# Mean-pooled embeddings and a projection: a table of operations, nine weight chunks on chip, a ring of twelve rows

### Which function is being tuned?

```
valid = ids < 12500                                  # ids: 512 users x 200, int32, drawn from 35 to 109961
emb   = emb_table[where(valid, ids, 0)] * valid      # emb_table: 12500 x 512, f32
mean  = emb.sum(axis=1) / max(valid.sum(axis=1), 1)  # 512 x 512
out   = mean @ proj_w + proj_b                       # proj_w: 512 x 12500, f32; out: 512 x 12500, f32
```

### Which lines change?

Nearly the whole program is written anew; the arithmetic of a projection stays. The order of the 100 projections is now a table (`VISITS`): each entry is a chunk and the tiles that are multiplied with it. `plan` makes of it the loads of weights (46, against 45 before) and the list `work`. Nine chunks are on chip (`RING = 9`); `w_lo` takes the place in SBUF of `w_raw`, so a load waits until the last projection of the chunk nine loads earlier is done. Gathered rows go through one ring of 12, for all tiles; tile 0 has 32 rows, all summed on TensorE, and the others 36, summed on VectorE into PSUM. More than these are handled in loops at the end of each tile. The diagonals are made on ScalarE. The constants (`ramp`, `ident`) are made on VectorE instead of by iota on GpSimd, and the memset of the bias parts is gone from GpSimd. For the first 20 entries the bias is still a matmul; for the 80 projections after them a DMA spreads the bias row over the partitions and ScalarE copies it into the PSUM bank (`seed`) before the matmuls add to it. All results are copied out by ScalarE, and SyncE issues the stores.

```diff
-RING = 5
...
+FIRST_ROWS = 32
+LATER_ROWS = 36
+ALL_ROWS = FIRST_ROWS + (TILES - 1) * LATER_ROWS
+RING = 9
+ROW_RING = 12
+BANKS = 4
+OUTS = 4
+SPREADS = 3
+DIAGONALS = 16
+ALONE = 20
+VISITS = (
+    [(c, (0,)) for c in range(ALONE)]
+    + [(c, (1,)) for c in range(ALONE - RING, ALONE)]
+    + [(c, (0, 1)) for c in range(ALONE, CHUNKS)]
+    + [(c, (2,)) for c in range(CHUNKS - RING, CHUNKS)]
+    + [(c, (1, 2)) for c in range(5)]
+    + [(c, (3,)) for c in (21, 22, 23, 24, 0, 1, 2, 3, 4)]
+    + [v for n in range(5) for v in ((5 + n, (1, 2, 3)), (ALONE - 4 + n, (3,)))]
+    + [(10, (1, 2, 3))]
+    + [(c, (2, 3)) for c in range(11, 16)]
+)
+HIGH_LAG = 3
+LOW_LAG = 11
+TURN_LEAD = 2
...
+def plan():
+    loads, work, at = [], [], {}
+    for entry, (c, tiles) in enumerate(VISITS):
+        if c not in at or at[c] < len(loads) - RING:
+            at[c] = len(loads)
+            loads.append(c)
+        work += [(at[c], q, entry) for q in tiles]
+    assert sorted((loads[v], q) for v, q, _ in work) == [(c, q) for c in range(CHUNKS) for q in range(TILES)]
+    return loads, work
...
+    spreads = [e for e in range(len(VISITS)) if e >= ALONE]
+    seeds = {n: i for i, n in enumerate(n for n, w in enumerate(work) if w[2] >= ALONE)}
+    seeds_by = {s: max(i for n, i in seeds.items() if work[n][2] == e) + 1 for s, e in enumerate(spreads)}
+    none = float(1 << 24)
...
+        w_hi = sb("w_hi", [P, RING, depth, chunk], F32R)
+        with nc.sbuf_tensor("w_raw", [P, RING, depth, chunk], F32) as w_raw:
+            pass
+        w_lo = sb("w_lo", [P, RING, depth, chunk], F32R)
...
+            def load(v):
+                if v >= RING:
+                    sp.wait_ge(projected, last[v - RING] + 1)
+                sp.dma_start(w_raw[:, v % RING], w_view[:, :, columns(loads[v])]).then_inc(w_landed[v % RING], 16)
...
+            def spread(s):
+                if s == 0:
+                    sp.wait_ge(rows_summed, FIRST_ROWS)
+                    sp.wait_ge(bias_rounded, 2)
+                if s >= SPREADS:
+                    sp.wait_ge(seeded, seeds_by[s - SPREADS])
+                c = VISITS[spreads[s]][0]
+                sp.dma_start(bias_wide[:, s % SPREADS, :], bias_line[:, columns(c)].partition_broadcast(P)
+                             ).then_inc(spread_landed[s % SPREADS], 16)
...
+            def gather(n, q, k):
+                if n >= ROW_RING:
+                    before = n - ROW_RING
+                    if before < FIRST_ROWS:
+                        pool.wait_ge(rows_summed, before + 1)
+                    else:
+                        pool.wait_ge(rows_added, before - FIRST_ROWS + 1)
+                pool.indirect_dma_start(
+                    rows[:, n % ROW_RING, :], None, table_dram,
+                    bass.IndirectOffsetOnAxis(pick[:, q, k:k + 1].bitcast(U32), 0),
+                    bounds_check=items - 1, oob_is_err=False).then_inc(row_landed[n % ROW_RING], 16)
...
+            def add_extra():
+                pe.wait_ge(mean_made, 1)
+                for k in range(depth):
+                    mm = pe.matmul(user_ps[:, k, :], mean[:, k * P:(k + 1) * P], ident[:, :], start=False, stop=False)
+                mm.then_inc(mean_turned, 1)
+            for n in range(FIRST_ROWS):
+                if n == FIRST_ROWS - ROW_RING + SLOTS:
+                    add_extra()
+                pe.wait_ge(row_landed[n % ROW_RING], 16 * (n // ROW_RING) + 16)
+                pe.wait_ge(diagonals_ready, n + 1)
+                for k in range(depth):
+                    mm = pe.matmul(user_ps[:, k, :], rows[:, n % ROW_RING, k * P:(k + 1) * P],
+                                   diagonals[:, n % DIAGONALS, :], start=(n == 0 and k == 0),
+                                   stop=(n == FIRST_ROWS - 1 and k == depth - 1))
+                mm.then_inc(rows_summed, 1)
...
+            def project(n):
+                v, q, _ = work[n]
+                j, b = v % RING, n % BANKS
+                if n == begin[q]:
+                    pe.wait_ge(user_lo_ready, q + 1)
+                pe.wait_ge(w_lo_ready, v + 1)
+                if n in seeds:
+                    pe.wait_ge(seeded, seeds[n] + 1)
+                else:
+                    if n >= BANKS:
+                        pe.wait_ge(copied, n - BANKS + 1)
+                    c = loads[v]
+                    pe.matmul(out_ps[b][:, :], bias_pick[:, c:c + 1].to_broadcast([2 * QUAD, P]), bias_parts[:, :],
+                              start=True, stop=False)
+                for k in range(depth):
+                    hi, lo = user_hi[:, q, k, :], user_lo[:, q, k, :]
+                    pe.matmul(out_ps[b][:, :], hi, w_hi[:, j, k, :], start=False, stop=False, skip_group_check=n in seeds)
+                    pe.matmul(out_ps[b][:, :], hi, w_lo[:, j, k, :], start=False, stop=False, skip_group_check=n in seeds)
+                    mm = pe.matmul(out_ps[b][:, :], lo, w_hi[:, j, k, :], start=False, stop=(k == depth - 1),
+                                   skip_group_check=n in seeds)
+                mm.then_inc(projected, 1)
...
+            def diagonal(n):
+                if n >= DIAGONALS:
+                    act.wait_ge(rows_summed, n - DIAGONALS + 1)
+                act.activation(diagonals[:, n % DIAGONALS, :], ident[:, :], ACT.Copy, scale=weight[:, 0, n:n + 1]
+                               ).then_inc(diagonals_ready, 1)
+            def high(v):
+                act.wait_ge(w_landed[v % RING], 16 * (v // RING) + 16)
+                act.activation(w_hi[:, v % RING], w_raw[:, v % RING], ACT.Copy).then_inc(w_hi_ready, 1)
...
+            def copy_out(n):
+                act.wait_ge(projected, n + 1)
+                if n >= OUTS:
+                    act.wait_ge(stored[n % OUTS], 16 * (n // OUTS))
+                act.activation(out_sb[:, n % OUTS, :], out_ps[n % BANKS][:, :], ACT.Copy).then_inc(copied, 1)
+            def seed(n):
+                s = spreads.index(work[n][2])
+                act.wait_ge(spread_landed[s % SPREADS], 16 * (s // SPREADS) + 16)
+                act.wait_ge(copied, n - BANKS + 1)
+                act.activation(out_ps[n % BANKS][:, :], bias_wide[:, s % SPREADS, :], ACT.Copy).then_inc(seeded, 1)
...
+            for v in range(RING):
+                high(v)
...
+            for n in range(len(work)):
+                for q in range(1, TILES):
+                    if n == turn[q]:
+                        user_high(q)
+                copy_out(n)
+                if n + BANKS in seeds:
+                    seed(n + BANKS)
+                for v in range(RING, len(loads)):
+                    if last[v - RING] + HIGH_LAG == n:
+                        high(v)
...
+            def sort_later(q):
+                whole = LATER_ROWS // SLOTS
+                for r in range(whole):
+                    find(q, r)
+                    strike(q, round_of(q, r))
+                find(q, whole)
+                settled(q)
...
+            def low(v):
+                j = v % RING
+                dve.wait_ge(w_hi_ready, v + 1)
+                for k in range(depth):
+                    ins = dve.tensor_tensor(w_lo[:, j, k, :], w_raw[:, j, k, :], w_hi[:, j, k, :].bitcast(F32),
+                                            ALU.subtract)
+                ins.then_inc(w_lo_ready, 1)
...
+            def add_row(m):
+                q, k, n = 1 + m // LATER_ROWS, m % LATER_ROWS, FIRST_ROWS + m
+                if k == 0:
+                    dve.wait_ge(weights_ready, q + 1)
+                    if q > 1:
+                        dve.wait_ge(mean_made, q)
+                row, part, total = rows[:, n % ROW_RING, :], weight[:, q, k:k + 1], acc[k % 2][:, :]
+                dve.wait_ge(row_landed[n % ROW_RING], 16 * (n // ROW_RING) + 16)
+                if k < 2:
+                    dve.tensor_scalar(total, row, part, None, ALU.mult).then_inc(rows_added, 1)
+                    return
+                dve.wait_ge(rows_added, m - 1)
+                if k == LATER_ROWS - 2:
+                    dve.wait_ge(mean_turned, q)
+                    to = mean[:, :]
+                else:
+                    to = total
+                dve.scalar_tensor_tensor(out=to, in0=row, scalar=part, in1=total, op0=ALU.mult, op1=ALU.add
+                                         ).then_inc(rows_added, 1)
...
+            for v in range(RING):
+                if v == 3:
+                    sort_later(2)
+                if v == 6:
+                    sort_later(3)
+                low(v)
+            dve.wait_ge(loops_ready, 1)
+            dve.wait_ge(mean_cleared, 1)
+            add_extra(0)
+            dve.sem_inc(mean_made, 1)
+            user_low(0)
+            for m in range((TILES - 1) * LATER_ROWS):
+                for v in range(RING, len(loads)):
+                    if 2 * last[v - RING] + LOW_LAG == m:
+                        low(v)
+                add_row(m)
+                q = 1 + m // LATER_ROWS
```

(239 more changed lines are left out.)

593 lines of the change are left out of this document (155 added, 438 removed).

### What does the profiler show before the change?

The page is one execution under the profiler, slowest core; times in us unless marked ns, Lnnn a source line. Parts: engine busy times, 40 slices in busy tenths (PEclk is TensorE's granted clock), DMA queues, the critical chain, the costliest instruction groups (busy, mean ns, idle before and its releaser), DMA issues.

```text
span 398.1 us, 4604 instructions
## 1 busy us (share of the span) xinstructions
PE 325.4 (82%) x1475; PEld 269.9 (68%) x1475; DVE 253.7 (64%) x384; ACT 122.3 (31%) x107; POOL 220.2 (55%) x172
## 2 busy tenths in 40 slices
PE   0396545996007999999999999997599999999996
PEld 0295434874005888888888888885488888888885
DVE  4749457788756699986019984500895449867422
ACT  1720004751001455551148221130531136432100
POOL 0878878788778888883378887100771010830000
PEclk9999685999555999999999999999599999999999
DMA  7985816995209999945998563593299867971322
GB/s 227 350 285 153 301 45 208 356 320 171 54 2 346 395 398 400 388 145 155 400 405 305 165 206 104 153 395 125 88 380 402 307 219 269 396 269 75 129 77 103
DMA packets 49982, 96.25 MB, mean 242 GB/s; under 512 B 7155, under 2 KB 43557, under 8 KB 49953
## 3 DMA queue, kind: packets, MB, share of 16 engines
q1 hardware_dynamic: 24358, 46.64, 32.6%
q0 software_dynamic: 11200, 23.71, 18.0%
q10 hardware_dynamic: 14400, 25.61, 17.2%
HBM read 83.34 MB, written 25.60 MB: 274 GB/s over the span
## 4 chain that ended last, share of the span: by engine, by line
PE 31%; issue 26%; POOL 23%; DMA 12%; DVE 3%; POOLq 2%; SPq 2%; DVEq 0%
POOL rows L255 22%; PE out_ps L423 9%; PE out_ps L425 9%; PE out_ps L424 9%; DMA rows<-table_dram,pick 8%; PE user_ps L392 3%; DMA rows<-bias_dram 3%; SPq L212 1%; DMA ids<-ids_dram 1%; DVE w_lo L603 1%; DVE acc L583 1%; POOLq L255 1%; POOLq L190 0%; POOLq L192 0%; DVEq L192 0%
## 5 line engine op out<-in xcount | busy, mean ns | idle before, releaser
L255 POOL DMA_INDIRECT rows<-table_dram,pick x140 | 184.2, 1316 | 53.9 <-issue 52.4
L423 PE MATMUL out_ps<-w_hi,user_hi 128*128 128x500 f32 x400 | 157.9, 395 | 7.1 <-DVE w_lo L603 7.1
L425 PE MATMUL out_ps<-w_hi,user_lo 128*128 128x500 f32 x400 | 158.3, 396 | 0.0
L424 PE MATMUL out_ps<-w_lo,user_hi 128*128 128x500 f32 x400 | 157.7, 394 | 0.0
L603 DVE TENSOR_TENSOR w_lo<-w_raw,w_hi 128x2000 fp32r<-128x2000 f32 x45 | 101.3, 2254 | 21.5 <-ACT w_hi L472 20.3
L472 ACT ACTIVATE w_hi<-w_raw 128x2000 fp32r<-128x2000 f32 x45 | 84.4, 1882 | 97.1 <-PE out_ps L425 64.2
L583 DVE SCALAR_TENSOR_TENSOR acc<-rows,keep,acc 128x512 f32<-128x512 f32 x110 | 77.5, 747 | 24.3 <-DMA rows<-table_dram,pick 22.0
L423 PEld LDWEIGHTS out_ps<-w_hi,user_hi 128*128 128x128 f32 x400 | 76.9, 192 | 23.1 <-issue 7.5
L424 PEld LDWEIGHTS out_ps<-w_lo,user_hi 128*128 128x128 f32 x400 | 76.7, 192 | 16.5
L425 PEld LDWEIGHTS out_ps<-w_hi,user_lo 128*128 128x128 f32 x400 | 76.7, 192 | 15.8
L335 POOL PARTITION_BROADCAST rows<-rows x25 | 32.8, 1390 | 85.5 <-DMA rows<-bias_dram 29.1
(11 more groups left out here) (50 smaller groups left out, 74.1 us busy)
## 6 DMA issues: line engine op xcount, KB each, us to landing
w_raw<-weight_dram SPq DMA_DIRECT2D x45, 1000.0 KB, 8.4
logits_dram<-out_sb ACTq DMA_DIRECT2D x100, 250.0 KB, 3.8
rows<-table_dram,pick POOLq DMA_INDIRECT x140, 4.8
ids<-ids_dram SPq DMA_DIRECT2D x1, 400.0 KB, 4.1
out_sb<-bias_dram SPq DMA_DIRECT2D x2, 48.8 KB
rows<-bias_dram SPq DMA_DIRECT2D x5, 9.8 KB
```

Of the source, the lines that this page charges most:

```text
L255: pool.indirect_dma_start(rows[:, h, k, :], None, table_dram, bass.IndirectOffsetOnAxis(pick[:, q, h, k:k + 1].bitcast(U32), 0), bounds_ch ...
L423: pe.matmul(out_ps[b][:, :], hi, w_hi[:, j, k, :], start=(not forth and k == 0), stop=False)
L424: pe.matmul(out_ps[b][:, :], hi, w_lo[:, j, k, :], start=False, stop=False)
L425: mm = pe.matmul(out_ps[b][:, :], lo, w_hi[:, j, k, :], start=False, stop=(k == depth - 1))
```

### How long did it take before?

| | |
|---|---|
| median of 3 runs | 399.82 us (399.8 to 401.26) |
| the profiled execution: its time, its span | 399.73 us, 398.1 us |
| TensorE busy (PE), weight loads (PEld) | 325.4 us (82%), 269.9 us (68%) |
| VectorE (DVE), ScalarE (ACT), GpSimd (POOL) busy | 253.7 us (64%), 122.3 us (31%), 220.2 us (55%) |
| mean granted TensorE clock | 0.926 of full |
| DMA | 96.25 MB, mean 242 GB/s |

### Faster or slower?

Change in run time: +12.6%.

The changed kernel takes 450.74 us (446.18 to 451.77), the one before 399.81 us: ratio 1.126 (95% interval 1.116 to 1.137), slower by an eighth. The forecast was 354 us, between 336 and 384.

A forecast was written before the change was run, and what follows sets the result against it. The prediction took GpSimd's gathers as the bound: 140 end near 234 us, last mean some 6 us later, then 42 projections (113 us), 358 us with the tail, above TensorE's 338. It put the end at 354 us, between 336 and 384.

The forecast's parts named there:

- longer chain: GpSimd: 140 gathers at 1.316 us plus about 0.3 us idle, from 7.5 us to near 234; then last mean and projections, 358 us.
- the last mean: Closed some 6 us after GpSimd's 140 gathers, which end near 234 us.
- 42 projections: On TensorE after the last mean: 42 projections of twelve matmuls, 113 us.
- the first gather: On GpSimd, without the iotas: can start near 7.5 us, 5.5 us earlier than 12.95 us.
- the projections began: On TensorE: projections start near 60 us, against 65.98 us before.
- the 23.1 us of waiting for mean 1: TensorE's wait for the second mean: should go, with twenty tile 0 projections before tile 1 is needed.
- late weights: TensorE's 7.1 us wait for a remainder of the weights: nine chunks on chip should remove most of it.
- TensorE's own chain: 1,220 matmuls at 0.224 us take 273 us; from projections near 60, with some 5 us of tail, it ends at 338.
- The bias rows spread by DMA: 250 KB per visit, sharing queues with loads, gathers and stores: named within the strongest way to a slower kernel.
- a bias matmul: On TensorE: priced at 0.224 us like every matmul; seeding by ScalarE takes 35 of them off.
- The rival that was named: 37 later weight loads each 2 us late: TensorE stalls 74 us, its clock halves, near 430 us; slower 0.06.

### Why was the prediction wrong?

**The main cause.** Each of the four user tiles runs, before its mean is closed, one pass of the loop for rows beyond the fixed 32 or 36, although the loop's count is 0: the loop as written ran its body once all the same. A pass is eight gathers that move next to nothing (8 x 1.0 to 1.5 us on GpSimd, 0.30 us between them) with eight additions of weight zero, and it stands in GpSimd's order between the last row of one tile and the first of the next. With a test for a count above 0 around the loop, and nothing else changed (the guarded kernel), it took 374.8 us in place of 450.7: the passes cost 75.9 us, some 5 of which may be something else (below), and without them the change would have been a gain of 6% over the 398.9 us measured for the kernel before beside it. With the pass of tile 0 alone put back the kernel took 391.9 us.

**Where the 75.9 us lie.** The first projection began at 85.4 us with the passes and at 63.1 us without (22.3 us; TensorE's own wait for that pass was 15.8 us). The first matmul of it in the kernel after and in the guarded one:

```profile
85.41 0.46 PE L336 MATMUL out_ps<-bias_parts,bias_pick 64*128 64x500 f32 x1 [1.62 <-DVE user_lo L488]
```

```profile
63.08 0.46 PE L337 MATMUL out_ps<-bias_parts,bias_pick 64*128 64x500 f32 x1 [1.71 <-DVE user_lo L489]
```

The waits for means 1, 2 and 3 were 20.9, 13.5 and 12.6 us with the passes, and 7.2 us in all without: 39.8 us more. TensorE's waits for the bias rows that ScalarE copies into PSUM were 10.0 us with the passes and 4.6 us without, 5.4 us more. That is 67.5 us of the 75.9. For the other 8.4 us the traces give a reason that no run measured by itself: during a wait the granted clock is at its lower level (0.50 from 150 to 160 us, 1.2 of 2.4 GHz), and it was lower in the stretches behind the waits too (mean granted clock 0.87 from 166 to 232 us and 0.93 from 246 to 310 us, against 0.97 in the guarded kernel from 130 to 249 us; 0.10 of 66 us and 0.04 of 64 us make some 9 us, an estimate).

Not all of the 22.3 us is the pass of tile 0. In this trace one gather of tile 0, at 43.23 us, lasted 7.54 us (shown in the last section); in the four traces of its variants the gather at that place took 1.05 or 1.06 us. One of the four is the guarded kernel with the pass of tile 0 put back, and there the first projection began only 16.7 us later than without the pass. So some 5 us of the 75.9 may come from this gather and not from the passes. The four executions of the changed kernel took 446.2 to 451.8 us; in which of them a gather was held, but for the one profiled, isn't shown.

A pass does more than its own gathers (10.8 us for tile 1, 152.30 to 163.12 us): it also keeps GpSimd from running ahead. In front of the pass of tile 1 GpSimd stood idle for 16.33 us, and the first row of tile 2 was gathered only behind mean 1. In the guarded kernel the gather at 131.44 us, right behind mean 1, is the 79th of the 140, already the eleventh of tile 2.

**The step that failed.** The prediction's longer chain was GpSimd's: 140 gathers from 7.5 us on, the last mean near 240 us, 42 projections behind it, and the end at 354 us. In it the loops for further rows were priced at nothing. The trace after has 172 gathers, and the last mean was closed at 322.9 us; without the passes it was closed at 246.0 us. The closing addition in the kernel after and in the guarded one:

```profile
322.17 0.69 DVE L537 TENSOR_TENSOR mean<-mean,acc 128x512 f32<-128x512 f32 x1 [0.21 <-DVE mean L508]
```

```profile
245.31 0.69 DVE L539 TENSOR_TENSOR mean<-mean,acc 128x512 f32<-128x512 f32 x1 [1.46 <-issue]
```

The 140 are right for these inputs (there is nothing more to gather); what was not looked at is what such a loop does at a count of 0. The hint was in the old code: for its later tiles it puts a test (`If(doubles_q > 0)`) around its own loop of that kind, and the new code has none. The change removes that test.

**What held.** Without the iotas on GpSimd the first gather came at 6.85 us (forecast 7.5, before 12.95). Without the passes the projections began at 63.1 us (forecast near 60, before 65.98), the 23.1 us of waiting for mean 1 shrank to 7.2 us, late weights cost TensorE 1.2 us (7.1 before), and the last mean was closed at 246.0 us (forecast 240). So the guarded kernel's 374.8 us lies inside the range of 336 to 384 that was given for the change as read.

**What was mis-sized.** The guarded kernel is 20.8 us above the forecast of 354. The chain of gathers no longer sets its end: TensorE waits there for mean 1 alone, not for means 2 and 3, so from mean 1 on TensorE's own chain, which the prediction let end at 338 us, sets the end. Behind the last mean stand 44 projections and not 42, since a mean is turned two projections ahead of its use (`TURN_LEAD = 2`); they took 121 us (248.1 to 368.7 us) where 113 were reckoned. The bias rows spread by DMA (13.6 MB) were mentioned only as a risk: guarded, and with only three of the 53 rows spread, the kernel took 365.3 us, so they cost 9.6 us. And a bias matmul was priced at 0.224 us like the others. In the change its stationary operand has 64 rows, and it takes 0.31 us behind the matmul before it and 0.42 us ahead of the next, 0.73 us in place of 0.45 for the two steps. Timeline of the kernel after, TensorE alone, and the same place in the kernel before, where the bias had 128 rows:

```profile
88.39 0.39 PE L342 MATMUL out_ps<-w_hi,user_lo 128*128 128x500 f32 x1
88.70 0.49 PE L336 MATMUL out_ps<-bias_parts,bias_pick 64*128 64x500 f32 x1
89.12 0.50 PE L340 MATMUL out_ps<-w_hi,user_hi 128*128 128x500 f32 x1
89.45 0.40 PE L341 MATMUL out_ps<-w_lo,user_hi 128*128 128x500 f32 x1
```

```profile
131.06 0.39 PE L425 MATMUL out_ps<-w_hi,user_lo 128*128 128x500 f32 x1
131.28 0.39 PE L420 MATMUL out_ps<-bias_parts,pick_row 128*128 128x500 f32 x1
131.51 0.39 PE L423 MATMUL out_ps<-w_hi,user_hi 128*128 128x500 f32 x1
131.74 0.39 PE L424 MATMUL out_ps<-w_lo,user_hi 128*128 128x500 f32 x1
```

From the matmul ahead of the bias to the second one behind it are 1.06 us after (88.39 to 89.45) and 0.68 us before (131.06 to 131.74): 0.38 us more, or 7.6 us if all 20 are like this one (an estimate). The rest of the 20.8 us stays open. The Trainium skill, in "TensorEngine Tiling (Array Packing)", section Key Properties, says that changing the tiling mode drains TensorE. The gaps here, going from 128 rows to 64 and back, would fit that if the 64 rows are such a change of mode; no run here varied the rows alone.

**The rival that was named** (each of the 37 later loads of weights 2 us late, 430 us) gave a time in the right direction for a reason that the runs do not bear out: TensorE itself waited 1.2 us for weights, and with the same late loads and the passes gone the kernel took 374.8 us. The bias path was tried too: with the 80 seeded projections given back to matmuls and the passes left in, the kernel took 458.9 us, 8 us more than the change as it stands, so the new way of setting the bias is not what made the kernel slower.

### What carries over to other kernels?

A loop with a count from the data is read for a count of 0 before it is priced at nothing: here its empty body ran once per tile and cost 76 us of 451. Work that stands between two tiles in an in-order queue costs its own time and also the running ahead that it stops, so the price is read from the idle time in front of it as well as from its busy time. When a profile after a change comes with instructions on a path that the data should never take, the count of instructions by line (here 32 gathers, 0.02 MB) points at the cause sooner than a sum of waits does.

### What did the runs show of the hardware that was not expected?

A GpSimd gather, 1.00 us when nothing is beside it, lasted in two cases as long as a row of VectorE subtractions that read two operands in SBUF. Timeline of the kernel after:

```profile
30.98 7.15 DVE L482 TENSOR_TENSOR w_lo<-w_raw,w_hi 128x500 fp32r<-128x500 f32 x12
...
31.64 7.38 POOL L254 DMA_INDIRECT rows<-table_dram,pick  x1 [0.30 <-issue]
...
42.74 7.16 DVE L482 TENSOR_TENSOR w_lo<-w_raw,w_hi 128x500 fp32r<-128x500 f32 x12
43.23 7.54 POOL L254 DMA_INDIRECT rows<-table_dram,pick  x1 [0.30 <-issue]
```

Beside three weight remainders in a row (7.15 us) one gather took 7.38 us, and again 7.54 us. Both end some 0.9 us behind the subtractions (39.02 against 38.13 us, 50.77 against 49.90 us), as if held by them; no run took the subtractions away. It isn't so every time: the first long gather is in the traces of the changed kernel and of all four variants (7.38 to 7.39 us), the second in this one alone. Beside the second row of subtractions in the guarded kernel, which started at the same 42.74 us, four gathers took 1.06 to 1.46 us each; why is open. The Trainium skill, "SBUF — State Buffer", section SBUF: two separate sides, says that VectorE and GpSimd share a pair of ports as an exclusive lock, held for a whole instruction, and that a VectorE operation with two SBUF inputs takes it only against a GpSimd operation that reads SBUF. The two long cases agree with it if a gather counts as such an operation, which no run here shows, and only in part: the gather was held over twelve instructions, not one.
